# Reordering the prologue of a graph attention kernel: a halved first piece, an earlier query product, spread global products

**Trace summary.** One profiled execution on the slowest core, in us unless ns is written; L12 is line 12 of the kernel. 1 busy time (PEld: TensorE's weight loads), 2 busy tenths in 40 slices (PEclk: granted clock), 3 DMA queues, 4 the chain that ended last, 5 costly groups with the idle time before them and its releaser, 6 DMA issues. The chain is left out here.

```text
span 860.2 us, 16466 instructions
## 1 busy us (share of the span) xinstructions
PE 836.0 (97%) x6790; PEld 826.1 (96%) x6790; DVE 727.0 (85%) x838; ACT 372.5 (43%) x508; POOL 348.9 (41%) x264
## 2 busy tenths in 40 slices
PE   8999899999999999999999999999999999999975
PEld 7898899999999999999999999999999999999974
DVE  5854697989898898989898989899898989898982
ACT  5533044454543534443545444453534354444443
POOL 5500354444444444334444434444434444443331
PEclk9999999999999999999999999999999999999988
DMA  8277210201121212102021112121110201110201
GB/s 287 87 238 267 98 50 14 86 27 50 52 61 37 75 38 68 44 26 87 25 71 41 50 38 74 38 74 37 52 60 26 87 26 52 60 51 25 63 14 37
DMA packets 40585, 57.92 MB, mean 67 GB/s; under 512 B 3520, under 2 KB 22080, under 8 KB 40512
## 3 DMA queue, kind: packets, MB, share of 16 engines
q1 hardware_dynamic: 40240, 56.64, 20.7%
q10 hardware_dynamic: 272, 0.26, 0.1%
HBM read 44.24 MB, written 12.65 MB: 66 GB/s over the span
## 5 line engine op out<-in xcount | busy, mean ns | idle before, releaser
L627 PE MATMUL s_ps<-q_in,k_hi 128*128 128x256 f32 x2048 | 373.1, 282 | 1.3 <-PEq L109 1.3
L627 PEld LDWEIGHTS s_ps<-q_in,k_hi 128*128 128x128 f32 x2048 | 315.8, 188 | 1.4 <-issue 1.4
L659 PE MATMUL o_ps<-v_hi,p_hi 128*128 128x258 f32 x1024 | 296.2, 289 | 4.2 <-ACT part L848 2.6
L661 PE MATMUL o_ps<-v_hi,p_lo 128*128 128x258 f32 x1024 | 290.0, 283 | 0.0
L660 PE MATMUL o_ps<-v_lo,p_hi 128*128 128x256 f32 x1024 | 289.2, 282 | 0.0
L627 PE MATMUL s_ps<-q_in,k_lo 128*128 128x256 f32 x1024 | 288.4, 282 | 0.0
L885 POOL TENSOR_TENSOR p_lo<-ring,p_hi 128x1024 fp32r<-128x1024 f32 x64 | 169.6, 2651 | 238.4 <-ACT p_hi L825 238.4
L825 ACT ACTIVATE p_hi<-ring 128x1024 fp32r<-128x1024 f32 x128 | 135.9, 1062 | 240.9 <-PE o_ps L661 239.7
L875 POOL MEMSET ring<- 128x1024 f32 x128 | 121.9, 955 | 246.5 <-DVE p_lo L726 186.7
L821 ACT ACTIVATE ring<-ring 128x1024 f32<-128x1024 f32 x128 | 134.9, 1054 | 185.8 <-DVE ring L720 185.3
L659 PEld LDWEIGHTS o_ps<-v_hi,p_hi 128*128 128x128 f32 x1024 | 194.7, 190 | 4.8 <-issue 2.8
(11 more groups left out here) (103 smaller groups left out, 629.3 us busy)
## 6 DMA issues: line engine op xcount, KB each, us to landing
mask_in<-in_mask SPq DMA_DIRECT2D x64, 256.0 KB, 2.8
self_values<-e_out SPq DMA_DIRECT2D x16, 260.0 KB, 3.0
e_in<-self_values SPq DMA_DIRECT2D x16, 260.0 KB, 2.7
stage<-in_xT SPq DMA_DIRECT2D x8, 512.0 KB, 6.8
stage<-in_mxT SPq DMA_DIRECT2D x8, 512.0 KB, 4.5
queries<-q_out SPq DMA_DIRECT2D x16, 256.0 KB, 3.6
q_raw<-queries SPq DMA_DIRECT2D x16, 256.0 KB, 3.0
mx_in<-in_mx SPq DMA_DIRECT2D x16, 256.0 KB, 3.6
```

What stands on the lines that cost most here:

```text
L627: last = nc.tensor.matmul(s_ps[:, j % 2, QB * k:QB * (k + 1)], a[:, c, at], q_in[:, b % 2, h, c], start=(n == 0), stop=(n == len(steps) - 1))
L659: nc.tensor.matmul(o[:, 0:VW], p_hi[:, p % 2, at], v_hi[:, tile], start=first, stop=False)
L661: last = nc.tensor.matmul(o[:, 0:VW], p_lo[:, p % 2, at], v_hi[:, tile], start=False, stop=final)
```

**Timings so far.**

- time, median of 3 runs: 862.3 us (862.26 to 864.82)
- the profiled execution: 861.94 us, its span 860.2 us
- TensorE matmuls (PE) busy: 836.0 us, 97% of the span
- VectorE (DVE) busy: 727.0 us, 85%
- ScalarE (ACT) busy: 372.5 us, 43%
- GpSimd (POOL) busy: 348.9 us, 41%

**Reference program.**

```python
x_bar = jnp.mean(x, axis=0, keepdims=True)                    # x: 4096 x 256
lQ, lK, lV = masked_x @ Wlq, x @ Wlk, x @ Wlv + blv
gQ, gK, gV = masked_x @ Wgq, x_bar @ Wgk, x_bar @ Wgv + bgv
es, eV = masked_x @ Wes, masked_x @ Wev + bev
local_scores = where(adj_matrix, lQ @ lK.T * scale, -1e9)      # 4096 x 4096
global_scores = gQ @ gK.T * scale
max_score = maximum(max(local_scores, axis=1), maximum(global_scores, es))
le, ge, ee = (exp(s - max_score) for s in (local_scores, global_scores, es))
denom = sum(le, axis=-1) + ge + ee
res = le / denom @ lV + ge / denom * gV + ee / denom * eV
return layernorm(x + maximum(res, masked_x))
```

**Patch.** The first piece of x is loaded, split and multiplied in two halves of 256 rows, without a sum on ScalarE; VectorE sums the piece by itself, and the buffer is loaded again only behind that sum. The query product goes ahead of the sixth piece's values, where it stood ahead of the seventh's. The mean goes behind the split of the query product and the seventh piece's first bias addition on VectorE. The global value goes ahead of the last values on TensorE, and the first self values go behind both query products of their piece.

```diff
             for i in range(NL):
                 if i == XS:
-                    sp.wait_ge(first_low, DC)
+                    sp.wait_ge(first_low, 2)
+                    sp.wait_ge(first_summed, 1)
...
-                sp.dma_start(stage[:, i % XS], xs[:, i]).then_inc(x_staged[i % XS], 16)
+                if i == 0:
+                    for n in range(2):
+                        half = slice(QB * n, QB * (n + 1))
+                        sp.dma_start(stage[:, 0, :, half], xs[:, 0, :, half]).then_inc(first_staged[n], 16)
+                else:
+                    sp.dma_start(stage[:, i % XS], xs[:, i]).then_inc(x_staged[i % XS], 16)
...
-            keys_high(0)
-            act.wait_ge(wlv_in, 16)
-            nc.scalar.activation(wlv_hi[:], wlv[:], ACT.Copy).then_inc(wlv_split, 1)
+            for n in range(2):
+                half = slice(QB * n, QB * (n + 1))
+                act.wait_ge(first_staged[n], 16)
+                nc.scalar.activation(k_hi[:, :, half], stage[:, 0, :, half], ACT.Copy).then_inc(key_hi, 1)
+                if n == 0:
+                    act.wait_ge(wlv_in, 16)
+                    nc.scalar.activation(wlv_hi[:], wlv[:], ACT.Copy).then_inc(wlv_split, 1)
             for i in range(1, NL):
                 keys_high(i)
                 if i >= 2:
                     values_high(i - 2)
-            values_high(NL - 2)
             act.wait_ge(mm_made, 1)
             nc.scalar.activation(mm_hi[:], m_ps[:], ACT.Copy, scale=SCALE).then_inc(mm_hi_done, 1)
+            values_high(NL - 2)
...
-            for c in range(DC):
-                dve.wait_ge(key_hi, c + 1)
-                nc.vector.tensor_tensor(k_lo[:, c, 0:LW], stage[:, 0, c], k_hi[:, c, 0:LW], ALU.subtract).then_inc(first_low, 1)
-            dve.wait_ge(wlv_in, 16)
-            dve.wait_ge(wlv_split, 1)
-            nc.vector.tensor_tensor(wlv_lo[:], wlv[:], wlv_hi[:], ALU.subtract).then_inc(wlv_split, 1)
+            for n in range(2):
+                half = slice(QB * n, QB * (n + 1))
+                dve.wait_ge(key_hi, n + 1)
+                nc.vector.tensor_tensor(k_lo[:, :, half], stage[:, 0, :, half], k_hi[:, :, half], ALU.subtract).then_inc(first_low, 1)
+                if n == 0:
+                    dve.wait_ge(wlv_in, 16)
+                    dve.wait_ge(wlv_split, 1)
+                    nc.vector.tensor_tensor(wlv_lo[:], wlv[:], wlv_hi[:], ALU.subtract).then_inc(wlv_split, 1)
+            nc.vector.tensor_reduce(x_sum[:, :, 0], stage[:, 0], AX, ALU.add).then_inc(first_summed, 1)
...
             for i in range(NL - 2):
                 piece_values(i)
-
+            dve.wait_ge(mm_hi_done, 1)
+            nc.vector.scalar_tensor_tensor(mm_lo[:], m_ps[:], SCALE, mm_hi[:], ALU.mult, ALU.subtract).then_inc(mm_split, 1)
+            add_bias(VT - 4, 0)
+            values_low(VT - 5, 1)
             dve.wait_ge(key_hi, DC * NL)
+            dve.wait_ge(first_summed, 1)
             nc.vector.tensor_reduce(x_bar[:], x_sum[:], AX, ALU.add).then_inc(mean_made, 1)
...
-            piece_values(NL - 2)
-            dve.wait_ge(mm_hi_done, 1)
-            nc.vector.scalar_tensor_tensor(mm_lo[:], m_ps[:], SCALE, mm_hi[:], ALU.mult, ALU.subtract).then_inc(mm_split, 1)
+            add_bias(VT - 3, 1)
+            values_low(VT - 4, 0)
             dve.wait_ge(g_key_made, 1)
             nc.vector.tensor_copy(g_key[:], g_ps[:, 0:DC]).then_inc(g_key_in, 1)
             add_bias(VT - 2, 0)
             values_low(VT - 3, 1)
-            dve.wait_ge(g_score_made, 1)
+            rows_low(0, 0)
+            dve.wait_ge(g_val_made, 1)
             dve.wait_ge(self_in, 64)
             nc.vector.tensor_scalar(wev[:, :, 1:2], g_ps[:, 2:2 + DC].unsqueeze(2), SCALE, None,
                                     ALU.mult).then_inc(g_score_in, 1)
-            rows_low(0, 0)
             add_bias(VT - 1, 1)
             values_low(VT - 2, 0)
+            dve.wait_ge(global_in, 64)
+            nc.vector.tensor_tensor(g_val[:, 0:D], g_ps[:, 16:16 + D], bgv[:], ALU.add).then_inc(g_val_done, 1)
...
-            for i in range(NL - 2):
+            for i in range(NL - 3):
                 piece_values(i)
             pe.wait_ge(lqk_in, 32)
...
             last.then_inc(mm_made, 1)
+            piece_values(NL - 3)
             piece_values(NL - 2)
...
-            last.then_inc(g_score_made, 1)
-            values(NL - 1, 1)
             pe.wait_ge(mean_made, 3)
-            pe.wait_ge(g_score_in, 1)
             for c in range(DC):
                 last = nc.tensor.matmul(g_ps[:, 16:16 + D], x_wide[:, c], wgv[:, c], start=(c == 0), stop=(c == DC - 1))
             last.then_inc(g_val_made, 1)
+            values(NL - 1, 1)
             pe.wait_ge(mm_split, 1)
...
                 for j in range(DC):
                     queries(i, h, j)
-                    if not inner(i - 1) and j == 0:
-                        pe.wait_ge(wev_split, 2)
-                    for t in range(2 * j, 2 * j + 2):
+                    if inner(i - 1):
+                        for t in range(2 * j, 2 * j + 2):
+                            self_values(i, h, t)
+                if not inner(i - 1):
+                    pe.wait_ge(wev_split, 2)
+                    for t in range(LT):
                         self_values(i, h, t)
```

More of the change, by code:

```diff
@@ L147, in prologue @@
         x_staged = [sem(f"x_staged_{n}") for n in range(XS)]
+        first_staged = [sem("first_staged_half_0"), sem("first_staged_half_1")]
+        first_summed = sem("first_summed")
         m_staged = [sem("m_staged_even"), sem("m_staged_odd")]
@@ L154, in prologue @@
         v_made, v_added, v_hi_done, v_lo_done = sem("v_made"), sem("v_added"), sem("v_hi_done"), sem("v_lo_done")
-        mean_made, g_key_made, g_key_in, g_score_made = sem("mean_made"), sem("g_key_made"), sem("g_key_in"), sem("g_score_made")
+        mean_made, g_key_made, g_key_in = sem("mean_made"), sem("g_key_made"), sem("g_key_in")
         g_score_in, g_val_made, g_val_done = sem("g_score_in"), sem("g_val_made"), sem("g_val_done")
@@ L250, in keys_high @@
             def keys_high(i):
-                act.wait_ge(x_staged[i % XS], 16 * (i // XS + 1))
+                act.wait_ge(x_staged[i % XS], 16 * (i // XS + (i % XS > 0)))
                 for c in range(DC):
@@ L395, in _ @@
             values_low(VT - 1, 1)
-            dve.wait_ge(g_val_made, 1)
-            dve.wait_ge(global_in, 64)
-            nc.vector.tensor_tensor(g_val[:, 0:D], g_ps[:, 16:16 + D], bgv[:], ALU.add).then_inc(g_val_done, 1)
             rows_low(1, 1)
@@ L436, in values @@
                         pe.wait_ge(key_lo, DC * i)
-                    else:
-                        pe.wait_ge(first_low, DC)
+                if i == 0:
+                    pe.wait_ge(first_low, n + 1)
                 if inner(t - 2):
```

**Effect.** New time over old: 1.0046, so close to no change.

The changed kernel takes 867.23 us (median of 20 executions, 862.61 to 870.28) against 862.2 us before (860.58 to 865.46): ratio 1.0046, 95% interval 1.0031 to 1.0061. On the chip of the first experiments it is 867.29 against 861.31 us, ratio 1.0069 (1.0052 to 1.0086).

The account below looks back on a forecast made before the run. The prologue, the first 66 of 860 us, was taken to set the saving, with TensorE almost always busy behind it. Between 1.7 us gained without a clock drop and 0.2 with one, about 1 us: 861.2 us, 80% 859.0 to 863.4.

Parts of the forecast that it names:

- the forecast gain: Whole kernel: about 1 us, the middle between 1.7 us without a clock drop and 0.2 us with one.
- the earlier start: Prologue: values start perhaps 1 us before 7.83 us; nothing left of it, since later products wait for GpSimd.
- the row of the 1.04 us wait: TensorE, 33.36 to 41.56 us: waits 1.04 us for g_key, then half clock, about 1.5 us; both removed, 2.5 us.
- The strongest way to slower: Half-sized rows delay loads, GpSimd starts 1 us later, new wait drops the clock longer: 864 us; slower overall 0.08.
- the wait for the mean: TensorE ahead of the global key: seventh piece done near 32.9 us, mean near 34.4 us, new wait about 1.5 us.
- to fill a wait of TensorE and save 0.3 us: Query product (1.5 us, 28.76 to 30.30) moves into TensorE's wait for GpSimd, as at 25.78 us; saves about 0.3 us.
- The size of the old half-clock stretch: TensorE behind the g_key wait: matmuls every 0.21 instead of 0.12 us, twelve values and four global ones, about 1.5 us.
- its prize: TensorE, 33.36 to 41.56 us: removing the g_key wait and the half clock behind it would give 2.5 us.
- Without any fall of the clock: Queries start near 39.9 instead of 41.56 us, 1.7 us gained; with a drop of the old size, 0.2 us.

Follow-up runs that it names:

- the first experiments: Follow-up runs on a chip where the changed kernel took 867.29 us against 861.31 us before, ratio 1.0069.
- with only the first wait filled: Changed kernel plus seven products of zeros on TensorE behind the first piece's values, in the 3.1 us wait: 864.55 us.
- with both filled: Changed kernel plus seven products of zeros behind the first piece's values and four in the 1.65 us wait for the mean: 862.55 us.
- Two waits in a row ahead of the first activation: Kernel before with only the first piece's load cut into two halves, ScalarE waiting for each on its own semaphore: 864.64 us.
- one wait for both halves: Kernel before with only the first piece's load cut into two halves, both counted by one semaphore: 862.07 against 862.03 us, ratio 1.0010.

**Why the prediction was wrong.**

The forecast was 861.2 us, a gain of about 1 us; the kernel lost 5 to 6 us.

**The main cause is the halved first piece.** With the first piece put back whole, and everything else as changed, the kernel took 862.23 us, against 867.29 us for the change on the same chip (861.31 us before). Alone in the kernel before, the halved piece cost 4.5 us (865.80 us). The rest of the change, without it, is 0.9 us slower than before (ratio 1.0020, 1.0008 to 1.0031), so the forecast gain is not in it either. With the halved piece the values start 1.42 us earlier and the first piece's products are through 2.71 us earlier; TensorE then stands still for 3.12 us ahead of the second piece, which GpSimd delivers no earlier. In an execution of 865.2 us the granted clock is 0.50 from 14 to 17 us, right behind this wait, and the products come every 0.21 instead of every 0.12 us. That execution is 2.3 us longer than one of 862.9 us whose clock stayed up at the same place, and the start of its attention is 2.2 us later. In every kernel with the halved piece TensorE also waits 0.45 us for VectorE at one place deep in the attention, which the changed kernel reaches 0.7 us later than the kernel before; in no other kernel does it, and why is not shown. When products of zeros filled the wait, the changed kernel took 864.55 us: 2.7 us came back from work that computes nothing.

The step that failed was this one: the earlier start was expected to leave nothing, neither a gain nor a cost, since GpSimd sets the pace. That there is no gain was right. But a wait of TensorE was priced at its idle time alone, while the row of the 1.04 us wait had shown that a wait can cost a half-clock stretch as well. What the runs showed in its place: the halved piece alone costs 4.5 us, and the wait that its earlier start opens brings, in the execution of 865.2 us, the half clock and a slower pace of the pieces, together 2.2 us. The strongest way to slower named in advance, 864 us, had late loads and a clock that falls behind the wait for the mean. The loads were late (GpSimd starts 0.45 us later, 0.78 us in another trace), but the wait ahead of the second piece was not in it. The Trainium skill, page "TensorE: Matmul & The Clock Gate", section "HAM oscillation — how this bites in real kernels", says that when TensorE waits too long for its next operands, the work behind the wait starts at the low clock. This case agrees in the execution with the 3.40 us wait; in another execution a wait of 3.12 us did not lower the clock, while one of 2.90 us did in the kernel with the halved piece alone.

**A delay in this stage is not made up.** It went unsaid in the forecast that the pieces have slack behind the first. They have little: VectorE needs 3.4 us for each piece in either kernel, and in the kernel before it has no pause from the second piece to the mean, so that most of what it loses ahead of the second piece stays lost. Where the second piece was made 3.7 us late by work on TensorE at full clock, the mean still started 2.5 us late, and 2.4 us were lost (863.55 against 861.11 us). In the execution with the half clock it is worse, since VectorE then takes 4.01 us for a piece until the last one, and GpSimd and ScalarE wait for it. VectorE's low part of the values takes 0.95 and 1.6 us by turns there; it takes 0.68 us when GpSimd is idle. Three pieces at 0.6 us more are 1.8 of the 2.2 us by which the attention is late. The Trainium skill, page "SBUF — State Buffer", section "Who interferes with whom", says that a VectorE instruction with two inputs in SBUF contends with a GpSimd instruction that reads SBUF; the three durations of this one operation agree. What starts the pace of 4.0 us stays open. It stands in all three traces with the half clock behind the wait for the second piece and in none of the other twelve; the late piece at full clock did not start it.

**The wait for the mean came as forecast, 1.2 us later.** Expected were the mean near 34.4 us and a wait of about 1.5 us; it was ready at 35.56 us (its last step starts at 35.39 us and takes 0.17), and the wait was 1.65 us. Behind the shift are a second piece 0.45 us later and the early query product. That product was to fill a wait of TensorE and save 0.3 us. It holds up the sixth piece instead: VectorE waits 0.74 us for that piece, and its next low part takes 1.60 us. With the mean in its old place on VectorE and the query product early, the mean starts 1.43 us later than before, and only 0.19 us of that is a later second piece. Whether the wait for the mean lowers the clock is not seen in a trace: in the four with this wait the clock stayed up. The times speak for it: with only the first wait filled, four of six executions stayed at 864.5 to 865.2 us, and with both filled all twelve lay between 861.4 and 863.3 us (median 862.55 us).

**The size of the old half-clock stretch was right, but not every execution has it.** 1.5 us was given for the half-clock stretch behind the wait for the global key. In the trace of the kernel before, the queries start 4.67 us behind the end of that wait. In three traces whose clock stayed up behind a wait of the same length, they start 3.10 or 3.11 us behind it: 1.6 us less. The forecast took its prize from one trace and counted it for every execution. With two products of zeros in that wait, and nothing else changed, the kernel before went from 861.37 to 860.42 us (ratio 0.9983, 0.9967 to 0.9999).

**The queries started later than forecast.** Without any fall of the clock 39.9 us was expected, a gain of 1.7 us; it was 41.23 us, a gain of 0.33 us. The mean and the second piece came later, as above. Behind that, the first self values lost 0.37 us to a wait for VectorE that was in no term, so that nothing was left at the start of the attention (88.93 against 88.78 us). The trace of before includes its half-clock stretch. In a trace of the old order whose clock stayed up (the kernel before with four products of zeros that delayed nothing), the attention starts at 87.80 us, 1.1 us ahead of the changed kernel.

**What the idea is worth.** With the first piece whole, the mean early on VectorE and the spread global products kept, TensorE has no wait between the mean and the queries, these start at 39.46 us, and the kernel takes 860.25 us against 861.37 us before (ratio 0.9976, 0.9963 to 0.9989). Halving the first piece again in that version gives 863.36 us (ratio 1.0021, 1.0012 to 1.0030).

Not settled: filling its wait does not bring the halved piece, alone in the kernel before, back to the time before (863.32 us against 861.37). In the trace with the fill GpSimd starts on the second piece 0.70 us later than before, and the place deep in the attention costs 0.7 us, which leaves about 0.5 us; the wait for the global key is 0.42 us longer there. No trace was taken of an execution above 867 us, so that its half-clock stretches were not seen.

**What to carry to other kernels.**

An earlier start ahead of an engine that sets the pace only makes the wait behind it longer, and on TensorE a longer wait can cost more than it saves: count the half-clock stretch with the idle time, and ask whether the stage behind it has slack to make up a delay. Ask also whether a product that is moved into a wait holds up the engine behind it. Filling a suspected wait with useless products is a cheap test for a lost clock, but it needs several executions of both kernels, since the clock can stay up without the filling. When the times of a kernel come in steps, look at the granted clock of each execution, and do not take the one profiled execution for the typical one.

**What the hardware showed that was not expected.**

- The same kernel ran with and without the half-clock stretch at the same wait: at full clock behind 3.12 us of standstill, at 0.50 behind 3.40 us, and a mean clock of 0.982 to 0.992 over 20 executions.
- A half-clock stretch from 38 to 41.5 us followed a wait of 1.04 us and eight products of one column in the kernel before; in three other traces a wait of 1.03 to 1.06 us and the same products left the clock up.
- At the end of the attention TensorE waits about 2.43 and 2.60 us in all fifteen traces. The clock fell behind the second wait in each, behind the first in twelve; where it did not, the attention, from its first product to the end, took 1.5 us less (769.9 against 771.4 us, for example).
- VectorE held two paces in the same loop, 3.40 and 4.01 us for a piece, and kept the slower one after the clock was back.
- Two waits in a row ahead of the first activation moved ScalarE's table load (1.28 us) behind the first of them, from 1.33 to 5.12 us; one wait for both halves left it in front, at 1.34 us (862.07 us, ratio to the kernel before 1.0010, against 864.64 us, ratio 1.0034).
